# Graph network on one core: VectorE evicts one of the eight pairs of count bins of each position of layer 0

### Which function is being tuned?

```python
m = jnp.concatenate([h[dst], h[src], edge_attr], axis=1) @ W + b
h = jax.ops.segment_sum(m, dst, num_segments=n_nodes)      # layers 0 to 2, relu after 0 and 1
msgs = (h @ W)[src] * norm[:, None]
h = jax.ops.segment_sum(msgs, dst, num_segments=n_nodes) + b   # layers 3 and 4
```

### What was edited?

In each of layer 0's 140 positions the sixth pair (number 5, bins 10 and 11) is copied from PSUM to SBUF by DVE with `tensor_copy`, with a semaphore of its own; ACT copies the other seven. DVE does it behind the last four bins' one-hot tiles (bins 12 to 15) of the same position. A bin of pair 7 (bins 14 and 15) writes the banks that pair 5 held, and so waits on DVE's semaphore; the window's store waits on both semaphores.

```diff
+    PAIRS = PER_WINDOW // 2
+    DVE_PAIR = 5
...
+        def pair_evicted(eng, number):
+            w, i = divmod(number, PAIRS)
+            if i == DVE_PAIR:
+                eng.wait_ge(S["evicted_too"], w + 1)
+            else:
+                eng.wait_ge(S["evicted"], w * (PAIRS - 1) + i + (1 if i < DVE_PAIR else 0))
+        def window_evicted(eng, w):
+            eng.wait_ge(S["evicted"], (PAIRS - 1) * (w + 1))
+            eng.wait_ge(S["evicted_too"], w + 1)
...
                 def evict(number):                                   # ACT
+                    if i == DVE_PAIR:
+                        return
...
+                def evict_too(w):                                    # DVE
+                    number = w * PAIRS + DVE_PAIR
+                    dve.wait_ge(S["bin_done"], 2 * number + 2)
+                    reach(dve, window_stored[w % 2], 16 * (w // 2))
+                    dve.tensor_copy(pair_out(number), pair_in(number), saturate=False).then_inc(S["evicted_too"], 1)
...
                     four_bins(t, 3)
+                    if t < BUILT:
+                        evict_too(t)
                     if t in TURN_AT:
                         decode(TURN_AT[t])
...
-                    if number % 2 == 0:                              # PE, sum_bin
-                        reach(pe, S["evicted"], pair - 1)
+                    if number % 2 == 0 and pair > 1:
+                        pair_evicted(pe, pair - 2)
```

More of the change, by code:

```diff
@@ L308, in bass_gnn_resnorm @@
                  "hist_hot hist_summed hist_held prefix_ready cuts_ready cuts_out cuts_in "
-                 "key_landed key_turned decode_step decoded lane_hot bin_hot bin_done evicted").split()
+                 "key_landed key_turned decode_step decoded lane_hot bin_hot bin_done evicted evicted_too").split()
         S = {n: sem(n) for n in names}
@@ L319, in bass_gnn_resnorm, with pair_out, pair_in @@
         stored = [sem(f"stored{k}") for k in range(2)]
+        def pair_evicted(eng, number):
[7 more added lines that the diff above has]
+            eng.wait_ge(S["evicted_too"], w + 1)
+        def pair_out(number):
+            w, i = divmod(number, PAIRS)
+            to = counts[:, 2 + w % 2, :].rearrange("p (b g i c) -> p i b g c", b=BLOCKS, i=2, c=SPAN)
+            return to[:, :, :, i, :]
+        def pair_in(number):
+            return pair_bank[number % 2][:, :, 0:COLUMNS].rearrange("p i (b c) -> p i b c", c=SPAN)
         def before(layer, layers=range(LAYERS)):
@@ L553, in window_store @@
                 batch, v = divmod(w, CHUNKS)
-                sp.wait_ge(S["evicted"], PER_WINDOW // 2 * (w + 1))
+                window_evicted(sp, w)
                 sp.dma_start(matrix[batch * P:(batch + 1) * P, v * PIECE:(v + 1) * PIECE],
@@ L862, in evict @@
                 def evict(number):
-                    w, i = divmod(number, PER_WINDOW // 2)
-                    to = counts[:, 2 + w % 2, :].rearrange("p (b g i c) -> p i b g c", b=BLOCKS, i=2, c=SPAN)
+                    w, i = divmod(number, PAIRS)
+                    if i == DVE_PAIR:
+                        return
                     act.wait_ge(S["bin_done"], 2 * number + 2)
@@ L868, in evict @@
                         reach(act, window_stored[w % 2], 16 * (w // 2))
-                    act.copy(to[:, :, :, i, :],
-                             pair_bank[number % 2][:, :, 0:COLUMNS].rearrange("p i (b c) -> p i b c", c=SPAN),
-                             saturate=False).then_inc(S["evicted"], 1)
+                    act.copy(pair_out(number), pair_in(number), saturate=False).then_inc(S["evicted"], 1)
                 def late_parts(layer, c):
@@ L1729, in _ @@
                     steps_at(stages(EVEN, 0), first_plan, t)
-                pe.wait_ge(S["evicted"], BUILT * PER_WINDOW // 2)
+                window_evicted(pe, BUILT - 1)
                 for layer in range(1, LAYERS):
```

### What did one profiled run look like?

How to read it: one execution, slowest core, us unless ns; L and a number is a source line. 1 busy time by engine, 2 the same in 40 slices (tenths; PEclk the granted TensorE clock), 3 DMA queues, 4 the chain that set the end, 5 groups by cost and what they waited for, 6 DMA issues and landing times.

```text
span 4498.3 us, 78371 instructions
## 1 busy us (share of the span) xinstructions
PE 4193.9 (93%) x29751; PEld 2111.6 (47%) x29752; DVE 2344.2 (52%) x5218; ACT 1278.3 (28%) x2063; POOL 2778.1 (62%) x2739
## 2 busy tenths in 40 slices
PE   0489999999999999999999999999999999999998
PEld 0244444444444445555544555544555544555554
DVE  5588877878787412222215554543344343444545
ACT  1666666666676400010001111111011010000001
POOL 0376666666665147777747677654777773766674
PEclk7799999999999999999999999999999999999999
DMA  5466666666666687767686666677777778666664
GB/s 56 119 195 191 201 193 189 188 204 191 195 196 190 198 223 202 200 194 198 192 242 189 186 197 192 186 213 204 202 202 209 209 194 239 194 194 189 188 196 128
DMA packets 977482, 862.47 MB, mean 192 GB/s; under 512 B 268932, under 2 KB 921264, under 8 KB 977009
## 3 DMA queue, kind: packets, MB, share of 16 engines
q1 hardware_dynamic: 862480, 728.51, 54.0%
q0 software_dynamic: 74880, 115.33, 11.3%
q10 hardware_dynamic: 39746, 13.52, 1.7%
HBM read 716.86 MB, written 140.26 MB: 191 GB/s over the span
## 4 chain that ended last, share of the span: by engine, by line
PE 79%; DVE 9%; ACT 4%; issue 3%; POOL 2%; DMA 1%; SPq 1%; DVEq 1%; ACTq 0%; POOLq 0%
PE dense_sum L1635 20%; PE pair L1635 16%; PE dense_sum L1666 13%; PE pair L1666 9%; PE pair L1626 5%; DVE work L1354 3%; ACT counts L869 3%; PE window L1472 2%; POOL row_parts L646 2%; PE window L1478 2%; PE conv L1560 2%; PE side L1545 1%; PE conv L1563 1%; DVE onehot L1366 1%; PE pair L1478 1%
## 5 line engine op out<-in xcount | busy, mean ns | idle before, releaser
L1635 PE MATMUL dense_sum<-counts,parts 128*128 128x448 fp8e4 x5880 | 1459.0, 353 | 12.6 <-DVE sums_own L1381 7.2
L646 POOL DMA_INDIRECT row_parts<-table_a,index_held x928 | 965.9, 1041 | 526.5 <-issue 284.6
L646 POOL DMA_INDIRECT row_parts<-table_b,index_held x928 | 962.3, 1037 | 500.5 <-issue 365.1
L869 ACT CAST counts<-pair 128x784 fp8e4<-128x784 f32 x1120 | 856.9, 818 | 247.7 <-PE pair L1626 236.5
L1635 PEld LDWEIGHTS dense_sum<-counts,parts 128*128 128x128 bf16 x5880 | 553.7, 98 | 524.6 <-issue 106.9
L1626 PE MATMUL pair<-work 128*128 128x392 bf16 x2240 | 691.3, 334 | 113.0 <-ACT counts L869 56.9
L1635 PE MATMUL pair<-counts,parts 128*128 128x448 fp8e4 x3920 | 789.9, 353 | 0.0
L1354 DVE TENSOR_SCALAR work<-iota_x,work 128x392 bf16<-128x392 f16 x2240 | 640.7, 339 | 216.7 <-PE pair L1626 215.5
L1666 PE MATMUL dense_sum<-counts,parts 128*64 128x448 fp8e4 x5880 | 638.8, 357 | 0.0
L695 POOL DMA_INDIRECT row_parts<-table_x,index_held x464 | 519.7, 1120 | 126.7 <-issue 123.0
L1635 PEld LDWEIGHTS pair<-counts,parts 128*128 128x128 bf16 x3920 | 363.1, 98 | 405.5 <-issue 90.9
(11 more groups left out here) (205 smaller groups left out, 3017.6 us busy)
## 6 DMA issues: line engine op xcount, KB each, us to landing
counts<-matrix SPq DMA_DIRECT2D x700, 784.0 KB
matrix<-counts SPq DMA_DIRECT2D x140, 784.0 KB
row_parts<-table_a,index_held POOLq DMA_INDIRECT x928
row_parts<-table_b,index_held POOLq DMA_INDIRECT x928
edge_in<-in_edge_attr_dram SPq DMA_DIRECT2D x195, 64.0 KB
table_a<-turned_parts SPq DMA_DIRECT2D x56, 168.0 KB
table_b<-turned_parts SPq DMA_DIRECT2D x56, 168.0 KB
row_parts<-table_x,index_held POOLq DMA_INDIRECT x464
```

Of the source, the lines that this page charges most:

```text
L646: pool.indirect_dma_start(out=row_parts[:, k, j, :], out_offset=None, in_=tables[layer], in_offset=bass.IndirectOffsetOnAxis(ap=of_tile(j) ...
L869: act.copy(to[:, :, :, i, :], pair_bank[number % 2][:, :, 0:COLUMNS].rearrange("p i (b c) -> p i b c", c=SPAN), saturate=False).then_inc(S ...
L1635: pe.matmul(dense_of(layer, batch), parts[:, c * CHUNK + i, 0:2 * D], counts_of(slot, i), start=first, stop=False)
```

### How fast was the old version?

| what | before |
|---|---|
| median of 3 runs (lowest to highest) | 4499.1 us (4495.01 to 4502.25) |
| the profiled execution, its span | 4500.11 us, 4498.3 us |
| busy over the span: PE, DVE, ACT, POOL | 93%, 52%, 28%, 62% |
| 400 to 1000 us: PE, DVE, ACT, POOL busy | 552.20, 477.06, 406.40, 379.24 us |
| 1000 to 1500 us: PE, DVE, ACT, POOL busy | 458.59, 403.32, 341.67, 302.15 us |
| granted TensorE clock, 400 to 1700 us | 1.00 of full speed |

### Did it help?

The edit cost 2.2% of the run time.

| what | before | after |
|---|---|---|
| median (lowest to highest), 6 runs each | 4494.98 us (4490.93 to 4502.25) | 4595.1 us (4591.99 to 4603.58) |
| ratio of the two, 95% interval | | 1.0223 (1.021 to 1.0236) |
| span of the profiled execution | 4498.3 us | 4601.8 us |
| first to last bin of layer 0, by the timeline | 1357.9 us | 1458.9 us |
| busy over the span: DVE, ACT | 2344.2, 1278.3 us | 2465.4, 1192.7 us |

The change costs 100.1 us. Layer 0 is 101.0 us longer from first to last bin; the products of layer 1 on the banks of the pairs begin 99.9 us later (1711.0 against 1611.1 us).

The account below looks back on a forecast made before the run. Layer 0 was taken as bound by in-order TensorE, held back by the later of DVE's one-hot tiles or the evictions; 0.7 us over 140 positions adds 98 us, giving 4597 us, range 4525 to 4640 us.

Parts of the forecast that it names:

- The wait, forecast as 0.7 us by the mean: In layer 0, bin 14 waits for DVE's copy of pair 5: 0.7 us mean over 140 positions, 98 us.
- the position read: Layer 0's 68th position, read in the timeline: bin 14 was to start at about 819.2 instead of 818.31, 0.9 us later.
- where DVE isn't late: Layer 0 positions where the eviction starts as bin 11 ends: bin 14 was to lose some 0.2 us.
- The copy's length: DVE's copy of pair 5, 784 columns: 0.97 us, estimated from PSUM casts and additions of 255 and 408 ns.
- ACT's saved copy is worth little: ACT in layer 0: one copy less gains little, as ACT waits for bins 12 and 13 before pair 6 anyway.
- DVE's added work itself fits into its waits: DVE in layer 0: its 207 us of waiting for TensorE take in the added copies.
- the forecast sum: Whole kernel: 0.7 us over 140 positions of layer 0, 98 us, for a forecast time of 4597 us.
- The later layers end later by as much: Layers 1 to 4, which wait on nothing of this, end later by the same 98 us.

### Why was the prediction right, and which step of it missed?

**Main cause.** The time rose from 4494.98 to 4595.1 us because bin 14 of each of layer 0's 140 positions, which writes the PSUM banks that bins 10 and 11 held, now waits for a copy that DVE, working in order, does only behind the tiles of bins 12 to 15. The gap from bin 13 to bin 14 grew from 0.354 to 1.078 us by the mean, every other gap stayed within 0.03 us, and 140 times 0.72 us is 101 us. It was shown from both sides: with an unrelated piece of work of the same length at that place and bin 14 made to wait for it, while ACT did all the copies, the kernel took 4599.78 us, and without that wait 4530.82 us; with DVE copying the last pair instead, in the time in which it waits for TensorE anyway, 4516.08 us.

**The wait, forecast as 0.7 us by the mean: right in kind and in its mean, less so in its parts.** The forecast put it at 0.9 us in the position read, and that position lost 0.77 us (bin 12 to bin 14 took 1.48 us instead of 0.71). There the copy began 0.93 us behind the start of the four tiles, where the forecast took their whole recorded 1.00 us, and bin 14 started 0.05 us behind the copy's end. It also said that where DVE isn't late, 0.2 us are lost. The smallest of the 140 gaps was 0.51 us, so 0.16 us were lost there, but such positions are few: 9 lost under 0.35 us and 19 lost 0.85 us or more, and the median gap is 1.13 us. So the mean of 0.72 us is that of a usual loss of 0.78 us, and not of a mix of 0.9 and 0.2; that the two estimates averaged so near it is partly luck. The rows that carried this were the start of bin 12, ended by a tile of DVE, and the four tiles still in DVE's list behind which the copy had to go.

**The copy's length, estimated at 0.97 us from shorter reads of PSUM: right.** It took 0.958 us (0.954 to 0.975), against 0.818 on ACT. By the Trainium skill, "VectorE: DVE Perf Modes", section on the TRN2 errata, a copy from PSUM to SBUF takes VectorE 120 cycles at 0.96 GHz and ScalarE 172 at 1.2 GHz beside one per element; by that page the estimates are 0.94 and 0.80 us for 784 elements, and the trace agrees within 3%.

**ACT's saved copy is worth little: right.** With the pair of bins 10 and 11 taken off ACT and evicted by nobody, the kernel took 4495.1 us, a ratio of 0.9997 (0.9987 to 1.0007). The forecast's reason was that ACT waits for bins 12 and 13 before their pair in any case. The waits show more: TensorE's waits for ACT fell by 15 us, so something was given, but its waits for DVE's tiles rose by 14.

**"DVE's added work itself fits into its waits": missed in part.** A reciprocal of 0.94 us at the same place, which nobody waits for, cost 26 us (4524.8 against 4498.9). DVE's waiting for TensorE does take in most of the 131 us of such work (it fell from 215.0 to 132.1 us), but not all. In the first 94 us of layer 0 DVE had waited only 9.0 us, less than the 10.3 us that the eleven pieces of work there take, and TensorE's waits for tiles in that stretch rose from 6.3 to 12.8 us. Behind it the cost is spread thinly, and what carries it wasn't shown. In the changed kernel this doesn't come on top: bin 11 to bin 12 and the way to the next position are as before. DVE's waits there are still 199.6 us, so TensorE, held up at bin 14, seems to give DVE the time back; that was not tested by itself. So the forecast sum held although this step of it did not.

**The later layers end later by as much: right.** Layer 1's first products on the banks of the pairs began 99.9 us later, and the end came 103.5 us later in the profiled executions.

**What stays open.** With the copy moved into DVE's idle time 20 us of cost remain, and with the reciprocal that nobody waits for 26. The first eleven positions (84.3 us before, 93.7 and 91.7 us) hold about 7 to 9 us of either. In 168 to 262 us the granted clock was 0.81 and 0.85 there, against 0.90 before. The kernel in which nobody evicts bins 10 and 11 had 0.85 there as well and took 88.2 us for those positions, so that at a like clock the reciprocal's are still 3.5 us longer; but this is one execution of each, and how the rest divides between DVE's load and the clock wasn't separated.

### What carries over to other kernels?

Before moving an eviction to an engine with idle time, ask who waits for it and what stands ahead of it in that engine's list at that moment: idle time elsewhere in the period doesn't help a copy that is due now. If the engine also makes the inputs of the same consumer, the copy belongs where that engine waits for the consumer, even if another pair has to be chosen for it; here even that place cost 20 us, so it is cheaper and not free. And take the work away first without giving it to anybody: here that would have shown that nothing was to be had (4495.1 us against 4495.51).

### What did the runs show of the hardware?

An addition of 128x768 on DVE with two SBUF inputs, 140 times in layer 0, made GpSimd's indirect DMAs take 1280 ns by the mean instead of 1120, and 1242 in the kernel where bin 14 waits. The slow ones are those that ran beside it: in the first of these kernels the 111 that overlap an addition took 1772 ns by the mean, the other 353 took 1125. A reciprocal of nearly the same length with one SBUF input, and a sixth of the elements, left them at 1114, and the 134 that overlap one took 1060. By the Trainium skill, "SBUF — State Buffer", section "Who interferes with whom", a DVE instruction with two SBUF inputs contends with a GpSimd instruction that reads SBUF, and one with at most one input, outside the two-port modes, doesn't; these runs agree. A stand-in for another engine's work should use the same ports, not only the same time.
